# A graph network block on one core: distance factors doubled into row groups of 32, contiguous bias rows, and a new order of the work

## The edit

The three numbers of each node and a zero column are produced twice by the message product (its width goes from 132 to 136 columns). All eight columns become features, so that the factors fill two groups of 32 rows for each graph; both graphs of a pair share one `da` and one `db`, with 64 rows each. `dist` is called for t = 0 and t = 2 only and issues two matmuls of 32 rows next to each other, the first on one row group into one bank, the second, for the next tile of nodes, on the other row group into the other bank. It waits for one exponential more than before. The zero fills of `da`, `db` and `uv` are gone. The bias rows are stored four times in DRAM, so that each partition reads one contiguous run. The calls of all engines are put in another order, in the first pair, the repeated step and the last pair.

```diff
-MS = 128 + SE + 1
+SE_COLS = SE + 1
+MS = 128 + 2 * SE_COLS
-ROWS = KINDS * SE
-SIDE = 32
+GROUP = KINDS * SE_COLS
+SIDE = 2 * GROUP
...
-            sp.dma_start(bms[:], b_ms.rearrange("(a c d) -> a c d", a=1, c=1).to_broadcast([128, T, MS])
+            sp.dma_start(bms[:].rearrange("p t d -> p (t d)"), b_ms.rearrange("(a c) -> a c", a=1).to_broadcast([128, T * MS])
...
-                act.activation(da[b % 2][0:ROWS, :], bank[0:ROWS, :], ACT.Copy).then_inc(S["da_done"], 1)
+                act.activation(da[SIDE * (b % 2):SIDE * (b % 2 + 1), :], bank[0:SIDE, :], ACT.Copy).then_inc(S["da_done"], 1)
...
-                db[b % 2][0:ROWS, :], bank[SIDE:SIDE + ROWS, :]
+                db[SIDE * (b % 2):SIDE * (b % 2 + 1), :], bank[SIDE:2 * SIDE, :]
...
             def dist(b, t):
                 i = b % 2
-                if t < 2:
+                if t == 0:
                     pe.wait_ge(S["da_done"], b + 1)
                     pe.wait_ge(S["db_done"], b + 1)
-                if i == 0 and t == 1:
-                    pe.wait_ge(S["h_done"], b + 1)
-                    pe.wait_ge(S["hhi_done"], b + 1)
+                    if i == 0:
+                        pe.wait_ge(S["h_done"], b + 1)
+                        pe.wait_ge(S["hhi_done"], b + 1)
                 if i or t >= 2:
-                    pe.wait_ge(S["exp_done"], T * b + t - 1)
-                pe.matmul(bank_d[t % 2][:], da[i][:, tile(t)], db[i][:], start=True, stop=True).then_inc(S["dist_mm"], 1)
+                    pe.wait_ge(S["exp_done"], T * b + t)
+                for r in range(2):
+                    rows = slice(SIDE * i + GROUP * r, SIDE * i + GROUP * (r + 1))
+                    pe.matmul(bank_d[r][:], da[rows, tile(t + r)], db[rows, :], start=True, stop=True).then_inc(S["dist_mm"], 1)
```

The beginning of TensorE's repeated step, as an example of the new order (the first `keep_clock` matmuls ahead of `front_support(0)` also go from five calls to three, and two calls come later):

```diff
                 front_support(c)
+                main_factors(a)
                 tail_rows(pa)
                 tail_rows(pb)
-                main_factors(a)
                 main_factors(b)
+                dist(a, 0)
                 product(k, P00, 0)
+                product(k, P00, 1)
                 product(k, P10, 0)
-                dist(a, 0)
-                product(k, P00, 1)
                 product(k, P00, 2)
+                product(k, P01, 0)
                 product(k, P10, 1)
-                product(k, P01, 0)
+                dist(a, 2)
```

More of the change, by code:

```diff
@@ L110, in build @@
         uv = sb("uv", [128, 2 * T, 2 * SIDE], F32R)
-        square = sb("square", [128, 2 * T, SE])
-        da = [sb(f"da{i}", [128, N], F32R) for i in range(2)]
-        db = [sb(f"db{i}", [128, N], F32R) for i in range(2)]
+        square = sb("square", [128, 2 * T, 2 * SE_COLS])
+        da = sb("da", [128, N], F32R)
+        db = sb("db", [128, N], F32R)
         msg_hi = sb("msg_hi", [128, 2 * T, 128], F32R)
@@ L182, in features @@
         def features(side):
-            return uv[:, :, SIDE * side:SIDE * side + ROWS].rearrange("p t (c k) -> p t c k", k=KINDS)
+            return uv[:, :, SIDE * side:SIDE * side + SIDE].rearrange("p t (c k) -> p t c k", k=KINDS)
         def support_bank(n):
@@ L375, in _ @@
             front_xt(0)
+            roots(1)
+            front_pow_norm(0)
+            front_xt(1)
+            front_xt(2)
             channel_rstd()
[L377 to L380, removed]
+            front_pow_rstd(1, 0, T)
             filter_copies(0)
+            front_pow_norm(1)
             filter_copies(1)
-            front_xt(2)
-            front_pow_norm(1)
-            front_pow_rstd(1, 0, T)
+            filter_shared()
             front_xt(3)
@@ L392, in _ @@
             sums(1)
+            front_pow_rstd(3)
+            conv_x(0, 0)
+            conv_x(0, 1)
             roots(2)
-            conv_x(0, 1)
-            conv_x(0, 0)
-            front_pow_rstd(3)
             front_xt(4)
+            tail_x(0)
             def step(k):
@@ L653, in _ @@
             front_squares(0)
-            tanh_table()
+            conv1_high()
             front_tanh(0)
+            filter_pc()
             front_squares(1)
+            filter_cc()
+            front_tanh(1)
+            gru_high(0)
+            gru_high(1)
+            front_x1(0)
+            squares_ahead(2)
+            front_squares(2)
             filter_high(0)
[L658 to L661, removed]
+            front_x1t(0)
@@ L662, in _ @@
+            front_x1(1)
             filter_high(1)
-            front_x1t(0)
             filter_high(2)
-            front_x1(1)
-            conv1_high()
-            gru_high(0)
             front_x1t(1)
+            filter_high(3)
             front_squares(3)
+            filter_high(4)
             front_tanh(2)
-            filter_cc()
-            tanh_table()
+            features_high(0)
+            relu(0, h_hi, "hhi_done")
             relu(0, h, "h_done")
-            filter_high(3)
@@ L675, in _ @@
-            relu(0, h_hi, "hhi_done")
+            relu(1, h_hi, "hhi_done")
+            front_tanh(3)
+            factor_a(0)
+            factor_a(1)
             relu(1, h, "h_done")
             signals_high(0)
[L678 to L681, removed]
+            squares_ahead(3)
+            main_exp(0, 0)
+            signals_high(1)
+            msg_high(0)
+            main_exp(0, 1)
             filter_high(5)
-            signals_high(1)
@@ L684, in _ @@
-            factor_a(0)
-            front_tanh(3)
-            squares_ahead(3)
+            main_exp(0, 2)
+            main_exp(0, 3)
             squares_ahead(4)
-            main_exp(0, 0)
             squares_ahead(5)
+            main_exp(1, 0)
+            tanh_table()
+            main_exp(1, 1)
             conv_shared(0)
[L691 to L696, removed]
             msg_high(1)
-            main_exp(1, 0)
@@ L699, in _ @@
-            main_exp(1, 1)
             main_exp(1, 2)
-            gru_high(2)
-            logs(2)
             main_exp(1, 3)
-            nmp_high(0)
-            conv_high(0)
             tail_h(0)
             front_x1(2)
+            nmp_high(0)
+            tanh_table()
+            conv_high(0)
+            front_x1(3)
+            conv_high(1)
+            gru_high(2)
+            front_x1t(2)
+            logs(2)
             tail_r(0)
-            front_x1t(2)
-            conv_high(1)
@@ L755, in step @@
                 nmp_high(a)
                 conv_high(a)
+                conv_high(b)
                 main_exp(b, 3)
-                main_am_high(b, 1)
-                conv_high(b)
-                front_x1(c)
                 main_am_high(b, 2)
-                front_x1t(c)
+                tail_h(a)
                 main_am_high(b, 3)
                 tail_r(a)
+                front_x1(c)
                 front_x1(d)
+                front_x1t(c)
+                tail_n(a)
+                nmp_high(b)
@@ L1159, in _ @@
             front_moments(1, 1, 0, T)
+            filter_level2(0)
+            fill_pads()
+            conv1_low()
+            front_bias(1, 0, T)
+            filter_level2(1)
             front_norm(1)
             front_factor(1)
-            front_bias(1, 0, T)
             front_y1(1)
             front_stats(1)
+            stats_ahead(0)
             front_moments(2, 2, T, 2 * T)
-            filter_level2(1)
             front_bias(2, T, 2 * T)
+            stats_ahead(1)
+            sums_ahead()
             filter_low(0)
+            gru_low(0)
+            main_msg(0)
             front_x1lo(0)
-            conv1_low()
             front_norm(2)
-            gru_low(0)
-            stats_ahead(0)
             front_x1lo(1)
-            main_msg(0)
+            main_msg_last(0)
+            main_msg(1)
+            filter_low(1)
             front_factor(2)
[L1177 to L1181, removed]
             main_square(0)
@@ L1184, in _ @@
             front_norm(3)
-            filter_low(1)
+            front_y1(2)
+            factor_b(0)
+            front_factor(3)
+            main_h_low(0)
             filter_low(2)
+            factor_b(1)
+            front_stats(2)
             main_h_low(1)
-            front_stats(2)
             main_sums_low(0)
-            factor_b(0)
-            sums_ahead()
-            front_factor(3)
+            front_y1(3)
             main_sums_low(1)
@@ L1195, in _ @@
             filter_low(4)
-            factor_b(1)
-            filter_low(5)
-            front_y1(3)
             main_am(0, 0)
-            front_stats(3)
-            conv_u0(0)
             main_am(0, 1)
             main_am(0, 2)
-            conv_u1(0)
-            main_am(0, 3)
+            front_stats(3)
+            filter_low(5)
             front_moments(3, 4)
             series_of(2)
+            main_am(0, 3)
+            conv_u0(0)
+            conv_u1(0)
             gru_low(1)
+            front_bias(3)
             main_am(1, 0)
-            log_in(2)
-            main_am(1, 1)
+            conv_v(0, 0)
             conv_v(0, 1)
             conv_out(0, 1)
```

(220 more changed lines are left out.)

180 lines of the change are left out of this document (78 added, 102 removed).

## The computation

```python
xc = jnp.transpose(x, (0, 2, 1))
h = relu(bn(conv1d(xc, conv1_w, 0)))
x_conv = relu(bn(conv1d(h, conv2_w, 8)) + xc)          # 17 taps
s = x @ w_se.T + b_se                                  # 3 numbers per node
sq = jnp.sum(s * s, axis=-1)
dist = sq[:, :, None] + sq[:, None, :] - 2.0 * jnp.einsum('bnd,bmd->bnm', s, s)
A = jnp.exp(-dist) * mask                              # 512 x 512 per graph
msg = relu(x @ w_msg.T + b_msg)
x_nmp = jnp.einsum('bnm,bmd->bnd', A, msg)
# a GRU cell on (x_conv, x_nmp) with state x, then x + result, layer norm
```

## Where the time went without the edit

| what | value |
|---|---|
| time, median of 3 runs | 434.95 us (433.68 to 435.75) |
| profiled execution: its own time, its span | 434.94 us, 433.1 us |
| TensorE (PE) busy | 409.3 us, 95% of the span |
| VectorE (DVE) busy | 348.8 us, 81% |
| ScalarE (ACT) busy | 294.2 us, 68% |
| GpSimd (POOL) busy | 157.3 us, 36% |
| chain that ended last, share of PE | 69% |
| mean granted TensorE clock | 0.984 |

### Profiler output for the unedited kernel

The page is one execution under the profiler, slowest core; times in us unless marked ns, Lnnn a source line. Parts: engine busy times, 40 slices in busy tenths (PEclk is TensorE's granted clock), DMA queues, the critical chain, the costliest instruction groups (busy, mean ns, idle before and its releaser), DMA issues.

```text
span 433.1 us, 7677 instructions
## 1 busy us (share of the span) xinstructions
PE 409.3 (95%) x2576; PEld 356.4 (82%) x2576; DVE 348.8 (81%) x906; ACT 294.2 (68%) x779; POOL 157.3 (36%) x142
## 2 busy tenths in 40 slices
PE   8986998999999999999999999999999999979990
PEld 3675984789988998899988998899988998869870
DVE  5768997689886989699886989698886989689864
ACT  6359975776586685767586685767586685769353
POOL 2849074162413505152413505152503514141213
PEclk9999898999999999999999999999999999999996
DMA  8671321200520041201520050201420010001001
GB/s 282 266 286 48 123 78 45 98 2 24 172 98 2 2 160 36 98 2 26 170 99 0 2 171 25 98 0 38 160 98 2 0 50 1 2 1 50 2 0 48
DMA packets 9829, 30.97 MB, mean 72 GB/s; under 512 B 1088, under 2 KB 1856, under 8 KB 7616
## 3 DMA queue, kind: packets, MB, share of 16 engines
q1 hardware_dynamic: 9792, 30.50, 20.7%
HBM read 26.30 MB, written 4.19 MB: 70 GB/s over the span
## 4 chain that ended last, share of the span: by engine, by line
PE 69%; POOL 9%; ACT 8%; DVE 8%; issue 3%; DMA 2%; SPq 0%; POOLq 0%; ACTq 0%; DVEq 0%
PE bank_q L1471 12%; PE bank_p L1471 11%; PE bank_s L1382 5%; PE bank_d L1486 3%; PE bank_q L1367 3%; PE bank_q L1369 3%; PE bank_q L1368 3%; PE bank_p L1368 2%; PE bank_p L1369 2%; POOL root L277 2%; PE bank_p L1367 2%; PE bank_y L1368 2%; PE bank_y L1367 2%; PE bank_y L1369 2%; PE bank_d L1369 2%
## 5 line engine op out<-in xcount | busy, mean ns | idle before, releaser
L321 POOL TENSOR_TENSOR xd<-x1t,nn 128x512 f32<-128x512 f32 x16 | 20.8, 1303 | 95.7 <-ACT nn L634 95.7
L575 ACT ACTIVATE e<-bank_d 128x512 f32<-128x512 f32 x64 | 37.8, 600 | 21.5 <-PE bank_d L1486 21.4
L1382 PEld LDWEIGHTS bank_s<-xt,adj_sb 128*128 128x128 f32 x416 | 48.0, 192 | 0.7 <-issue 0.5
L1382 PE MATMUL bank_s<-xt,adj_sb 128*128 128x128 f32 x416 | 48.5, 275 | 0.0
L1033 DVE TENSOR_TENSOR am_lo<-e,am_hi 128x512 fp32r<-128x512 f32 x56 | 38.1, 682 | 7.0 <-ACT am_hi L579 7.0
L1028 DVE TENSOR_TENSOR e<-e,adj_sb 128x512 f32<-128x512 f32 x64 | 42.9, 680 | 0.0
L579 ACT ACTIVATE am_hi<-e 128x512 fp32r<-128x512 f32 x56 | 36.1, 645 | 6.7 <-DVE e L1028 6.0
L293 POOL TENSOR_TENSOR norm<-ss,pow_half 128x4 f32<-128x4 f32 x16 | 16.7, 1043 | 50.5 <-ACT squares L507 50.5
L312 POOL TENSOR_TENSOR cv<-u,x1t 128x512 f32<-128x512 f32 x16 | 20.7, 1320 | 27.9 <-DVE u L1045 27.9
L605 ACT ACTIVATE ghn<-bank_d,der 128x512 f32<-128x512 f32 x16 | 10.9, 681 | 26.1 <-PE bank_d L1369 26.1
L1471 PE MATMUL bank_q<-h_hi,conv_hi 128*128 128x260 f32 (+1 forms) x168 | 27.8, 289 | 0.3 <-issue 0.3
(11 more groups left out here) (275 smaller groups left out, 1234.9 us busy)
## 6 DMA issues: line engine op xcount, KB each, us to landing
adj_sb<-in_adj_t SPq DMA_DIRECT2D x16, 1024.0 KB, 5.7
out<-y_out SPq DMA_DIRECT2D x16, 256.0 KB, 5.9
x_rows<-in_x SPq DMA_DIRECT2D x14, 256.0 KB, 2.7
x_ahead<-in_x SPq DMA_DIRECT2D x6, 512.0 KB, 11.0
w_st<-in_w_conv SPq DMA_DIRECT2D x1, 1088.0 KB, 8.9
gru_st<-in_w_gru SPq DMA_DIRECT2D x1, 576.0 KB, 19.2
x_early<-in_x SPq DMA_DIRECT2D x2, 256.0 KB, 6.7
bms<-in_b_ms SPq DMA_DIRECT2D x1, 264.0 KB, 17.2
```

Source lines behind the costliest of these rows:

```text
L321: pool.tensor_tensor(xd[b % 2][:], x1t[b // 2 % 2][:, b % 2, :], nn[:], ALU.subtract).then_inc(S["xd_done"], 1)
L575: act.activation(e[:, b % 2, t, :], bank_d[t % 2][:], ACT.Exp, scale=2.0).then_inc(S["exp_done"], 1)
L1382: last = pe.matmul(support_bank(n)[:, tile(t)], adj_sb[n % 4][:, j, tile(t)], weighted(n)[:, j, :], start=j == 0, stop=j == T - 1)
```

## Timing with the edit

The kernel now needs 1.2% more time.

The changed kernel takes 439.71 us (median of 4 runs, 438.72 to 441.04) against 434.86 us before: the measured ratio is 1.0125, with a 95% interval of 1.0101 to 1.0148; the two medians by themselves differ by 4.85 us, 1.1%. It is slower. The profiled execution spans 439.2 us where the one before spanned 433.1; it is the longest of the four (441.04 us), so that the 6.1 us between the two traces are more than the 4.85 between the medians.

A forecast was written before the change was run, and what follows sets the result against it. TensorE, busy for 95% of the span, was taken to bound the kernel. Distance products, wider features, feature waits, start, and ends with other gaps gave 434.95 - 4.4 + 2.4 - 2 - 1.5 - 1 = about 428.5 us, range 420 to 437.

The forecast's parts named there:

- I estimate 0.1 us for each: At each pair of distance products on TensorE: weight load probably exposed by going from 128 rows to 32 and back, 0.1 us.
- The saving of the same sum: Distance products on TensorE: two matmuls on different row groups run at the same time, so 32 slots of 0.24 us go, 7.7 us.
- 4.4 us of gain: Distance products on TensorE: what is left of the 7.7 us saved after 0.1 us of exposed load per pair.
- the wait for the features: TensorE's 3.9 us of waiting should shrink by about 2, as the new order puts features ahead of a tail operation.
- the start: Before the first adjacency product: twelve warm-up matmuls in place of twenty, up to 4.4 us earlier, 1.5 counted.
- The way to slower that the forecast named: Distance pairs don't overlap; drain and exposed load each way, 2 x 0.19 us x 32 = 12 us, near 443 us; slower: 0.18.
- the 2.4 us for wider features: VectorE subtractions ahead of the factor transposes, 128x24 to 128x64: 0.3 us more per pair, 2.4 us if nothing hides it.

## Looking back

### Why the prediction was wrong

The forecast was 428.5 us (420 to 437), faster; the kernel takes 439.71 us against 434.86 before, slower by 1.1% between the medians and 1.25% by the measured ratio.

**The main cause.** The distance products on row groups of 32, with the doubled features that they need, cost more than they save. With these undone and the rest of the change kept (the zero fills came back with them; "full rows" below), the kernel took 430.37 us, 0.9916 of before; with them 439.71 us, 1.0125 of before. That is 8 to 9 us, about 2%. In the two traces, whose spans differ by more, 12.3 us, about 5 us lie around the pairs of distance products and 3.4 in a wait for the copy of `db` (4.1 against 0.7); the rest lies mostly with the wider features, which come later, and in the last pair. With that copy moved ahead in both kernels the row groups and their features still cost 6.8 us (434.91 against 428.15). The granted clock doesn't account for it: one execution with the row groups had a mean of 0.989 and took 438.72 us, and the four without them, at 0.983 to 0.993, took 428.81 to 430.98.

**The step that failed** was "I estimate 0.1 us for each" pair for going from 128 rows to 32 and back. It is 0.38 us. The saving of the same sum, one slot of 0.24 us per pair, was right: a second pair issued right behind the first added only 0.24 us, so the two matmuls do run at the same time. But 0.38 - 0.235 = 0.145 us per pair is a loss, 4.6 us over 32 pairs where 4.4 us of gain were forecast. That 0.38 is the price of this excursion was shown without any overlap: with the factors once and products over all 128 rows the kernel took 430.37 us, and 442.02 us when each product read only its first 32 rows; a pair went from 0.46 us to 0.85. The Trainium skill, "TensorEngine Tiling (Array Packing)", Key Properties, says that changing the tiling mode drains TensorE; it gives no price. The trace fits that: the weight load behind a pair starts only with its matmul, after 0.24 us of idle time, and the five matmuls on each side take 0.1 us longer.

The other terms of the sum mattered less, but they missed too: the wait for the features was to shrink by 2 us and grew by 0.5, while the start gained 2.65 us where 1.5 were forecast.

The way to slower that the forecast named, 443 us from a drain and an exposed load at 2 x 0.19 us per pair, had the size of the cost right and the reason half wrong: it took the two matmuls not to overlap. (Its terms, with the 2.4 us for wider features, add to 445 and not 443.) Of the two estimates of the cost it was the better one; that 2 x 0.19 meets the measured 0.38 doesn't show that the cost is two weight loads. It was set aside for a figure of 0.1 us that no row supported.

**The wait that the forecast did not see.** The new order puts the first distance product ahead of all convolution products of a step, and VectorE's low part of `h` ahead of the copy of `db`. In five steps TensorE stood still for 0.82 us there. Putting the copy first took the kernel from 439.71 to 434.91 us, 0.9 us a step. This is not separate from the main cause: with the factors once, the wait was absent from the five steady steps even in the unchanged order; by the traces, VectorE came to the low part sooner and met GpSimd's addition at another moment. The two remedies thus overlap: 430.37 us with the factors once and all 128 rows alone, 428.15 us with both.

**The doubled features.** The forecast gave them 0.3 us per pair on VectorE, from a 128x24 subtraction of 0.93 us. That one was drawn out: in the trace before, the same instruction takes between 0.19 and 1.01 us, with full rows 0.20, and one of 128x64 after takes 0.26. From the first of these subtractions to the end of the last, a step took 1.9 us before, 1.5 after and 0.6 with the features once in the new order, so that on VectorE the doubling cost 0.9 us a step there, drawn-out ones included. In a steady step it cost TensorE about 0.25 us. In the last pair, where little other work covers the features, TensorE waited 2.52 us in place of 1.61, and in the profiled execution then ran 3.4 us at a granted clock of 0.50. Together with its distance products, the last pair of graphs took 57.18 us against 54.06 with full rows. This share was read from traces; no kernel had the doubled features without the row groups.

**What was right.** TensorE bounds the kernel, and only its time and its waits count. The start gained 2.65 us, 1.5 forecast, and the wait for the features, 2.2 us in the six repeated steps before, is gone from these steps, though the first and the last pair wait longer and more than make up for it. Without the row groups the new order, with the contiguous bias rows, does bring a gain: a steady step takes 47.85 us against 48.43. How much of the gain at the start comes from fewer warm-up matmuls, from the bias rows (17.2 us to landing before, 12.5 after) or from the order was not tried.

### What to carry to other kernels

Running two small matmuls at the same time on two row groups pays only if enough of them stand next to each other: here an excursion to 32 rows and back cost 0.38 us and each overlapped pair saved 0.235. By these two figures two pairs in a row would have gained about 0.09 us, an estimate that no kernel tested, and every single pair lost. Zeros in the unused rows, which look like waste, kept TensorE's weight loads ahead of its matmuls. A busy sum that falls (23.7 to 16.5 us) doesn't show such a cost: measure from a start ahead of the group to a start behind it.

### What the runs showed of the hardware

- Four 32-row matmuls on two row groups and two on one row group took the same time among the same neighbours, 2.06 us from start to start; two on two groups took 1.82, two over all 128 rows 1.67.
- The same VectorE subtraction of 128x512 took 1.49 us when it began while GpSimd was adding, and 0.69 when it began at another moment; in the second case a GpSimd addition that mostly takes 0.72 to 0.76 us took 2.03. So it was VectorE that was held up in one kernel and GpSimd in another with the same order, in which the subtraction began 0.9 us earlier in the step. The Trainium skill, "SBUF — State Buffer", section "SBUF: two separate sides", describes a port pair that these two engines share as an exclusive lock, held for a whole instruction. The trace agrees: GpSimd's addition ends at 241.40 us and VectorE's subtraction at 241.95, 0.55 us later, a little under its undisturbed 0.67.
